# RWKV-style token mixing on eight cores: plain fp32 first projections, keys in PSUM, denominators first

## What was changed

The first layer norm's weight and bias are applied when the turned tokens are taken out of PSUM, and the first projections are plain fp32 products of them; keys are read by VectorE from PSUM. The statistics go by tile (0 and 1 together, 2, 3), and VectorE makes the first residual. The split of the kf weights comes early in ScalarE's and GpSimd's programs, and its load is issued before the gathers are waited for. All three denominator scans run ahead of the numerator scans; the inverse and the receptance are multiplied to a gain before the numerator sum is there. The bias columns of the first and second norm go; the second norm applies its bias ahead of the split. The diff is cut to the order of work:

```diff
+        turned_a, turned_b = (ps[:, 0], ps[:, 6]), (ps[:, 1], ps[:, 7])
+        key_a, key_s, value_a, value_rec_b, rec_a, swap_bank = (ps[:, n] for n in (2, 3, 4, 5, 6, 7))
+        dist_f = ps[:, 6]
+        keep_bank = [ps[:, 0], ps[:, 1], ps[:, 2]]
+        g_arg_bank, top_s, s_weight = ps[:, 3], ps[:, 7], ps[:, 3]
...
-            sp.dma_start(raw_qkv[:], w_qkv).then_inc(qkv_in, 16)
+            sp.dma_start(qkv_w[:], w_qkv).then_inc(qkv_in, 16)
             sp.dma_start(ident[:], ident_in_dram).then_inc(ident_in, 16)
+            sp.dma_start(raw_kf[:], w_kf).then_inc(kf_in, 16)
             sp.wait_ge(gathered[NT - 1], 16)
-            sp.dma_start(raw_kf[:], w_kf).then_inc(kf_in, 16)
...
             pool.wait_ge(pool_step, 1)
-            inv_sqrt("qkv0", 1)
-            inv_sqrt("qkv1", 1)
-            inv_sqrt("qkv0", 0)
-            inv_sqrt("qkv1", 0)
-            first_residual(0)
-            weigh_values(0)
-            first_residual(1)
-            weigh_values(2)
-            weigh_state(0, st_den, "F_den", 0)
-            weigh_values(1)
-            weigh_state(0, st_num, "F_num", 0)
-            weigh_state(0, st_den, "F_den", 1)
-            weigh_state(0, st_num, "F_num", 1)
-            weigh_centre(centre_a, "A_centre", vA, half(0))
-            weigh_centre(centre_s, "S_centre", vS, half(0))
-            weigh_centre(centre_a, "A_centre", vA, half(1))
-            weigh_state(1, st_den, "G_den", 1)
-            weigh_state(1, st_num, "G_num", 1)
+            first_inv_sqrt("tiles01")
+            first_inv_sqrt("tile2")
+            first_inv_sqrt("tile3")
             low_part(kf_w, raw_kf, kf_high, kf_low, 0)
             low_part(kf_w, raw_kf, kf_high, kf_low, 1)
+            weigh_values(0)
+            weigh_values(1)
+            weigh_state(0, st_den, "F_den")
+            weigh_values(2)
+            weigh_state(1, st_den, "G_den")
+            weigh_centre(centre_a, "A_centre", vA, slice(None))
+            weigh_state(0, st_num, "F_num")
+            weigh_centre(centre_s, "S_centre", vS, half(0))
+            weigh_state(1, st_num, "G_num", half(0))
...
             def decay_factors(s):
 
-                new, keep = new_in[:, s, :], keep_bank[s]
-                if s == 1:
-                    act.wait_ge(top_s_ready, 1)
+                d, new, keep = slot_distance(s), new_in[:, s, :], keep_bank[s]
                 act.wait_ge(d_ready, nth(DISTANCES, SLOTS[s]))
-                after(a.activation(new, dist[:, s, :], ACT.Relu))
+                new_done = step(a.activation(new, d, ACT.Relu))
+                keep_done = step(a.activation(keep, d, ACT.Relu, scale=-1.0))
+                act.wait_ge(act_step, new_done)
                 a.activation(new, new, ACT.Exp, scale=-1.0).then_inc(e_ready, 1)
-                after(a.activation(keep, dist[:, s, :], ACT.Relu, scale=-1.0))
+                act.wait_ge(act_step, keep_done)
                 a.activation(keep, keep, ACT.Exp, scale=-1.0).then_inc(e_ready, 1)
 
...
             a.activation(minus_eye[:], ident[:, 0:P], ACT.Identity, scale=-1.0).then_inc(minus_eye_ready, 1)
...
-            round_high("qkv0")
-            round_high("qkv1")
-            everything, low, up = slice(0, P), slice(0, CB), slice(CB, P)
-            take(kA[:], "kA", everything, bias_qkv)
-            take(kS[low, :], "kvB", low, bias_qkv)
-            take(kS[up, :], "kvB", low, bias_qkv, slice(None, None, -1))
+            low, up = slice(0, CB), slice(CB, P)
+            act.wait_ge(x_turned, 2)
+            affine(x_a[:, half(0)], turned_a[0][:, half(0)], slice(0, P), LN1_W).then_inc(xa_ready, 1)
+            affine(x_b[low, half(0)], turned_b[0][up, half(0)], up, LN1_W + 1).then_inc(xb_ready, 1)
+            affine(x_b[up, half_rev(0)], turned_b[0][up, half(0)], up, LN1_W + 1).then_inc(xr_ready, 1)
+            act.wait_ge(x_turned, 4)
+            affine(x_a[:, half(1)], turned_a[1][:, half(1)], slice(0, P), LN1_W).then_inc(xa_ready, 1)
+            act.wait_ge(kf_in, 16)
+            high_parts(kf_w, raw_kf, kf_high)
             decay_factors(0)
-            take(vA[:], "vA", everything, bias_qkv)
-            take(rA[:], "rA", everything, bias_half, func=ACT.Tanh, scale=0.5)
+            decay_factors(1)
+            act.wait_ge(value_filled, 1)
+            take(vA[:], value_a)
             decay_factors(2)
-            take(vS[low, :], "kvB", up, bias_qkv)
-            take(vS[up, :], "kvB", up, bias_qkv, slice(None, None, -1))
             weights("F")
-            decay_factors(1)
-            weights("S")
+            act.wait_ge(value_rec_filled, 1)
+            take(vS[low, :], value_rec_b[low])
+            take(vS[up, :], value_rec_b[low, ::-1])
             weights("G")
             weights("A_centre")
             weights("S_centre")
-            take(rB[low, :], "rB", low, bias_half, half(0), func=ACT.Tanh, scale=0.5)
-            take(rB[up, :], "rB", up, bias_half, half_rev(0), func=ACT.Tanh, scale=0.5)
+            weights("S")
+            act.wait_ge(rec_filled, 1)
+            take(rA[:], rec_a, func=ACT.Tanh, scale=0.5)
+            take(rB[low, :], value_rec_b[up, half(0)], func=ACT.Tanh, scale=0.5)
+            take(rB[up, :], value_rec_b[up, half_rev(0)], func=ACT.Tanh, scale=0.5)
             a.preload_act_table_set("natural_log_exp_and_others")
-            act.wait_ge(kf_in, 16)
-            high_part(kf_w, raw_kf, kf_high, 0)
+            invert("A")
             invert("B")
-            invert("A0")
-            invert("A1")
-            high_part(kf_w, raw_kf, kf_high, 1)
-            act.wait_ge(row_filled, 1)
-            act.wait_ge(rep_ready, 3)
-            after(a.activation(rf_bias[0:1, :], row_bank[0:1, 0:C], ACT.Identity))
-            a.activation(bias_kf[:], row_bank[:, C:C + NH], ACT.Identity).then_inc(kf_bias_ready, 1)
-            a.activation(rf_bias_h[32:33, :].bitcast(F32R), row_bank[32:33, 0:C], ACT.Identity)\
-                .then_inc(rf_row_high, 1)
+            act.wait_ge(z_ready, nth(NUMS, "B"))
+            a.activation(zB_rev[:], zB[:, ::-1], ACT.Identity).then_inc(zb_rev_ready, 1)
             a.preload_act_table_set("gelu_and_others")
-            round_high("mix0")
+            mix_activation_a(0)
...
+            def gain(name):
+
+                dve.wait_ge(taken_ready, nth(TAKEN, "rA" if name == "A" else "rB_rev"))
+                dve.wait_ge(inv_ready, nth(DENS, name))
+                dst, rec, inv = (gain_a, rA, inv_a) if name == "A" else (gain_b, rB, inv_b)
+                v.scalar_tensor_tensor(dst[:], rec[:], 1.0, inv[:], ALU.add, ALU.mult).then_inc(gain_ready, 1)
+
             def gate_values(name):
 
-                rec = rB[:] if name == "B" else rA[:, half(int(name[1]))]
-                dve.wait_ge(qkv_taken, nth(QKV_TAKEN, "rB_rev" if name == "B" else "rA"))
-                dve.wait_ge(num_filled, nth(SUMS, name))
-                v.scalar_tensor_tensor(gated(name), rec, 1.0, num_bank[name][:, 0:HT], ALU.add, ALU.mult)\
-                    .then_inc(y_ready, 1)
...
+                dve.wait_ge(gain_ready, nth(DENS, name[0]))
+                dve.wait_ge(num_filled, nth(NUMS, name))
+                v.tensor_tensor(dst, src, num_bank[name], ALU.mult).then_inc(z_ready, 1)
...
+            def mix_split(h):
+
+                c, low, up = half(h), slice(0, 64), slice(64, 128)
+                dve.wait_ge(t_filled, nth(LN, f"mix{h}"))
+                after(affine(mix_b[up, c], ln_banks()[1][up, c], up, LN2_W + 1))
+                v.tensor_copy(act_b[up, c], mix_b[up, c]).then_inc(mix_b_ready, 1)
...
-            keys, others = slice(0, 2 * P), slice(2 * P, QKV)
-            row_moments("qkv0")
-            low_parts(qkv_w, raw_qkv, qkv_high, qkv_low, keys)
-            row_moments("qkv1")
-            normalise("qkv0", h0)
-            normalise("qkv1", h0)
-            row_variances("qkv0")
-            row_variances("qkv1")
-            take_bias(1, slice(0, 2))
-            split_low("qkv0")
-            split_low("qkv1")
-            first_shift(0)
-            first_shift(1)
-            low_parts(qkv_w, raw_qkv, qkv_high, qkv_low, others)
+            read = []
+            for j in range(2):
+                dve.wait_ge(gathered[j], 16)
+                read.append(tile_statistics(h0, j))
+            for j in range(2):
+                last = tile_mean(0, j, read[j])
+            first_variances(0, slice(0, 2), last)
+            dve.wait_ge(gathered[2], 16)
+            first_variances(1, slice(0, 1), tile_mean(0, 2, tile_statistics(h0, 2)))
+            normalise_token(0)
+            normalise_token(1)
+            dve.wait_ge(gathered[3], 16)
+            first_variances(1, slice(1, 2), tile_mean(0, 3, tile_statistics(h0, 3)))
+            normalise_token(2)
+            first_residual(0)
+            first_residual(1)
+            normalise_token(3)
             dve.wait_ge(wu_ready, 2)
-            maxima(0)
+            dve.wait_ge(dve_step, edges)
```

(187 more changed lines are left out.)

478 lines of the change are left out of this document (205 added, 273 removed).

## The program it belongs to

```python
h = table[ids]                                  # one-hot product: a gather
x = layernorm(h); n = ln(x, ln1_w, ln1_b)
k, v, sr = n @ Wk_a.T, n @ Wv_a.T, sigmoid(n @ Wr_a.T)
# forward and backward scan over the tokens, w = decay / T, u = first / T
mm = max(m + w, k_t); e1 = exp(m + w - mm); e2 = exp(k_t - mm)
a, b, m = e1 * a + e2 * v_t, e1 * b + e2, mm    # yields (a, b, m) before the token
M = max(mf, mb, k + u); ef, eb, ec = exp(mf - M), exp(mb - M), exp(k + u - M)
y = (ef * af + eb * ab + ec * v) / (ef * bf + eb * bb + ec)
x = x + (sr * y) @ Wo_a.T
n = ln(x, ln2_w, ln2_b)
x = x + sigmoid(n @ Wr_f.T) * (relu(n @ Wk_f.T) ** 2 @ Wv_f.T)
h = h + x
h = h + gelu(layernorm(h) @ W_in.T + b_in) @ W_out
```

## The kernel as it stood

| what | value |
| --- | --- |
| three executions of the kernel | 88.39, 88.80 and 88.89 us, median 88.80 |
| span of the profiled execution, slowest core (6) | 86.3 us; it was not timed by itself, its own time lies within the three above |
| spans of all cores | 84.5 to 86.3 us |
| cores 2, 3, 5, 6 | 86.0 to 86.3 us, mean granted clock 0.980 |
| cores 0, 1, 4, 7 | 84.5 to 84.7 us, mean granted clock 1.000 |
| busy share PE / DVE / ACT / POOL | 87% / 63% / 51% / 46% |
| POOL power for the row statistics (L253) | 0.71 us for one |
| DVE normalise of one tile (L553) | 0.43 us |
| POOL product of 128x512 (L272) | 1.27 us for one |
| landing of one gathered tile after its issue | 2.5 us |

### Its profile

The page is one execution under the profiler, slowest core; times in us unless marked ns, Lnnn a source line. Parts: engine busy times, 40 slices in busy tenths (PEclk is TensorE's granted clock), DMA queues, the critical chain, the costliest instruction groups (busy, mean ns, idle before and its releaser), DMA issues.

```text
span 86.3 us, 1314 instructions; the slowest of 8 cores (84.5 to 86.3 us)
## 1 busy us (share of the span) xinstructions
PE 74.8 (87%) x448; PEld 65.7 (76%) x448; DVE 54.8 (63%) x139; ACT 44.2 (51%) x85; POOL 39.7 (46%) x45
## 2 busy tenths in 40 slices
PE   0499989999839829999699799999999999999980
PEld 0377947999528506788496499999999999999970
DVE  3744689898999999802979990977463954300120
ACT  5007017489990799921980798883022187273000
POOL 1287536740878389992083579699020030000000
PEclk9999999999999997599999999999999999999999
DMA  0771069999800000000000000000000000010111
GB/s 1 85 273 25 18 185 266 180 274 312 273 17 8 0 0 0 4 0 0 4 0 0 0 8 0 0 0 0 0 0 0 8 0 0 0 46 0 46 46 46
DMA packets 2214, 4.58 MB, mean 53 GB/s; under 512 B 593, under 2 KB 1427, under 8 KB 2208
## 3 DMA queue, kind: packets, MB, share of 16 engines
q1 hardware_dynamic: 2016, 4.40, 18.9%
q0 software_dynamic: 192, 0.10, 0.6%
HBM read 4.40 MB, written 0.39 MB: 56 GB/s over the span
## 4 chain that ended last, share of the span: by engine, by line
PE 66%; DVE 10%; ACT 9%; issue 6%; POOL 4%; DMA 2%; POOLq 0%; DVEq 0%; ACTq 0%
PE ps_o L941 14%; PE ps_t L898 9%; PE ps_c L840 5%; PE ps_t L941 5%; PE ps_c L836 4%; PE ps_c L837 3%; PE ps_o L840 3%; PE ps_c L831 3%; PE ps_c L834 3%; PE ps_c L832 3%; POOL ev L272 2%; PE ps_t L823 2%; DMA ids<-in_ids 2%; PE ps_c L898 2%; DVE act_b L564 2%
## 5 line engine op out<-in xcount | busy, mean ns | idle before, releaser
L253 POOL TENSOR_TENSOR rstd<-var_arg,minus_half 128x2 f32<-128x2 f32 x8 | 5.7, 714 | 14.4 <-DVE var_arg L526 12.0
L898 PE MATMUL ps_t<-still 128*128 128x512 f32 x20 | 7.6, 547 | 3.4 <-DVE still L714 3.4
L898 PEld LDWEIGHTS ps_t<-still 128*128 128x128 f32 x20 | 5.2, 272 | 4.6 <-DVE still L714 3.4
L941 PE MATMUL ps_o<-vf_w,work 128*128 128x192 f32 x48 | 8.3, 327 | 0.0
L424 ACT ACTIVATE work<-ps_c,vecs 128x256 f32<-128x256 f32 x12 | 5.7, 474 | 4.8 <-PE ps_c L837 3.5
L941 PEld LDWEIGHTS ps_o<-vf_w,work 128*128 128x128 f32 x48 | 7.7, 190 | 0.0
L304 POOL DMA_INDIRECT h<-in_table,rows x4 | 4.4, 1093 | 3.9 <-issue 3.9
L421 ACT ACTIVATE work<-ps_c,bias_kf 128x256 f32<-128x256 f32 x12 | 5.4, 471 | 0.9
L266 POOL TENSOR_TENSOR kf_w<-raw_kf,kf_w 128x768 fp32r<-128x768 f32 x2 | 3.8, 1888 | 3.8 <-ACT kf_w L352 3.8
L290 POOL TENSOR_SCALAR resid<-h,rstd,shift 128x192 f32<-128x192 f32 x4 | 4.9, 1243 | 1.2 <-DVE shift L702 1.2
L364 ACT ACTIVATE act_a<-ps_t,vecs 128x256 fp32r<-128x256 f32 x3 | 1.4, 474 | 7.2 <-PE ps_t L824 7.2
(11 more groups left out here) (209 smaller groups left out, 246.4 us busy)
## 6 DMA issues: line engine op xcount, KB each, us to landing
raw_kf<-in_w_kf SPq DMA_DIRECT2D x1, 768.0 KB, 4.6
raw_in<-in_w_in SPq DMA_DIRECT2D x1, 768.0 KB, 9.1
raw_qkv<-in_w_qkv SPq DMA_DIRECT2D x1, 640.0 KB, 5.0
vf_w<-in_w_vf SPq DMA_DIRECT2D x1, 576.0 KB, 11.0
out_w<-in_w_out SPq DMA_DIRECT2D x1, 576.0 KB, 12.1
out<-resid SPq DMA_DIRECT2D x4, 96.0 KB, 1.6
wo_w<-in_w_wo SPq DMA_DIRECT2D x1, 288.0 KB, 7.6
raw_rf<-in_w_rf SPq DMA_DIRECT2D x1, 192.0 KB, 6.5
```

The costliest lines, as they stand in the source:

```text
L253: g.tensor_tensor(rstd[:, e, k, :], var_arg[:, e, k, :], minus_half[:], ALU.pow)\
L898: mm(bank, still[:, 0:P], still[:], start=True, stop=True)
L941: ins = mm(o, hid[:, m, j * P:(j + 1) * P], w[:, m, :], start=(m == 0), stop=(m == NH - 1))
```

## Measured

New time over old: 1.079, so slower.

The changed kernel takes 95.44 us (95.32 to 95.67, four runs) against 88.84 us for the kernel before beside it: a ratio of 1.079, interval 1.073 to 1.086. It is 6.6 us slower, where 84.2 us was forecast.

A forecast was written before the change was run, and what follows sets the result against it. VectorE's scans and products bound the kernel up to the first attention output, TensorE after it; head 1.8, middle 1.2, tail 2 to 2.5 and small terms let about 4.6 us reach the end: 84.2 us, range 82.2 to 87.0.

The forecast's parts named there:

- The head: Start up to the first distance: that distance ends at 16.9 us instead of 18.7, a gain of 1.8.
- the earlier load of kf collides with the last gathers: Front of the kernel: the feed-forward weight load, issued earlier, meets the last gathered tiles; a loss of 0.3 us.
- the price of a plain fp32 product: Cost in the head of fp32 products: 0.44 us for 256 columns, 0.88 for two.
- Middle and tail: State products to gated halves: last state product near 35.1 us, gain 1.2; then a further 2 to 2.5 us.
- first gated half: Product of receptance, inverse and numerator sum for 256 tokens; ready near 37.7 us instead of 42.6.
- wait for the sums: Tail: VectorE's idle time for TensorE's sums shrinks from 4.11 us to about 1.
- The wait for the first inverse: Middle: VectorE waits about 1.2 us for it, since ScalarE is now nearly full.
- The mix stage: Mix normalisation after attention: four dependent VectorE steps instead of three, loss 0.4 us; TensorE bound as before from attention output.
- the gate's bias products: Behind the first gated half: the gate loses four bias products, a gain of 0.4 us.
- The clock: Granted at 0.86 of full between 30 and 42 us on the profiled core; this dip was counted unchanged.
- The other side: Four-pass keys and values and ScalarE's twelve serial decay passes delay numerators, half clock reaches sums: 89.5 us; slower 0.08.

## Looking back

### Why the prediction was wrong

**The main cause.** Two parts that the prediction priced at 0.3 and 0.4 us cost most, and the kernel became 6.6 us slower (95.44 against 88.84 us) where 4.6 us of gain were forecast. The early load of raw_kf, the first feed-forward weights, costs 4.4 us: with it put back behind the gathers alone, the kernel took 91.08 us instead of 95.44. The new split of the mix activations costs 6.3 us: with the old split alone (without the second norm's bias) it took 89.15 us. With both undone it took 84.25 us (again without that bias), against 88.9 us for the kernel before.

**The head (forecast: the first distance, VectorE's step behind the first key scan, ends at 16.9 us).** It ended at 24.5 us. The step that failed is "the earlier load of kf collides with the last gathers (loss 0.3)". The load ran against all four gathers, not the last ones, and a tile took 5.8 us from issue to landing instead of 2.5. TensorE then had 1.86 us of work between 8 and 14 us and its fp32 products began at half clock; and GpSimd's kf products, which the new order puts into the front, held VectorE's residuals at 2.16 us instead of 0.66 (on all eight cores of the changed kernel, on one of eight with the load alone put back). With the load put back and the old split the first distance ended at 19.0 us on the slowest core and at 17.6 to 18.0 us on the six with neither half clock nor this collision, so a part of the error is the forecast's own optimism on the rest of the head. One term of it is the price of a plain fp32 product, taken as 0.44 us for 256 columns from the products of the sums: those of the first projections follow one another in 0.63 us at full clock and in 1.15 us at half.

**Middle and tail (forecast: first gated half ready at 37.7 us, a wait of about 1 us).** VectorE's wait for the sums did fall from 4.11 to 1.04 us, as forecast. The forecast's terms don't give its 37.7, though: 42.6 less 1.2 in the middle and 2 to 2.5 in the tail is 38.9 to 39.4 us, and only with the head's 1.8, which the 1.2 already holds, do they come near it. With the load and the split undone the first gated half was ready at 38.4 us on the slowest core and at 35.8 to 36.3 us on the six undisturbed ones, so the gain of the new order was there and larger than those terms. The wait for the first inverse, forecast at 1.2 us, was 0.6 us or none. In the changed kernel the gain went into the late front: ready at 44.5 us.

**The mix stage (forecast: four dependent VectorE steps for three, 0.4 us, given back by the gate's bias products; from there on TensorE bound as before).** This is the step with the largest error. The stretch grew by 5.5 us on the slowest cores. The forecast counted the steps and took their durations as those of a free engine, and TensorE was not bound as before: it waited 4.3 us for the split instead of 0.43. The old steps read PSUM and kept 0.48 us beside a GpSimd product of 1.83 us; the new cast and subtractions have all their operands in SBUF and stood until that product was done: 1.42 us for the cast and 1.99 us for the 128x256 subtraction. With only GpSimd's two products (the low parts of the in_w weights) moved behind its squares they took 0.29 and 0.43 us and the kernel 91.15 us, so the collision and what follows it are the larger part of the 6.3 us: 2.7 us in the two steps, and the rest through the second fall of TensorE's clock, which no core had once the products were moved. With the load behind the gathers the same move gave 3.5 us, and the old split 3.3 more. The kernel before had a sign of it in the forecast's own rows: the product of 128x256 at 35.35 us took 0.94 us beside GpSimd, one of the same shape just ahead of it 0.48:

```profile
34.94 0.48 DVE L622 TENSOR_TENSOR st_den<-st_den,weight 128x256 f32<-128x256 f32 x1
```

The Trainium skill, "SBUF — State Buffer", section "SBUF: two separate sides", states that VectorE's instructions in a 2-port mode or (against a GpSimd instruction that reads SBUF) with two SBUF inputs share one port pair with GpSimd's, which whoever starts first holds for the whole instruction. These durations agree: the ends of the stopped steps lie 0.15 and 0.29 us behind the ends of the products, and where the subtraction started 0.05 us ahead of the product it kept 0.43 us.

**The clock (forecast: the dip counted unchanged).** It was not: the mean granted clock of the slowest core fell from 0.980 to 0.909. The first fall (0.50 from 14 to 24 us) followed 4.5 us without work, the second (0.69 from 60 to 64 us) TensorE's waits for the split. With the old split the clock stayed at 1.00 from 30 us on, on all cores. What a dip costs in the mix stage is seen with GpSimd's two products moved away: cores with one and without one differ by 1.6 us.

**The other side, as the prediction named it** (the fp32 products and ScalarE's chain hold back the numerators, half clock spreads into the sums, 89.5 us) was not the main way, and the result lies 5.9 us beyond it: with both parts undone the fp32 products and ScalarE's order are all still there, and the kernel takes 84.25 us. Half clock did come, but in the front, ahead of the sums. That 84.25 us is the number forecast for the whole change is in part chance, since the mix stage lost its bias there and the front gained more than forecast on most cores. The fastest kernel that keeps the bias (load late, GpSimd's products for in_w behind its squares) took 87.54 us, which is above the stated range of 82.2 to 87.0.

### What to carry to other kernels

Before a step is moved from PSUM to SBUF operands on VectorE, look at what GpSimd does at that time; a step of 0.3 us can take the rest of a GpSimd product, and moving the product only moves the collision unless its new place is checked too (2.39 us for a gain of 0.69 here). A weight load whose products start at 51 us does not belong ahead of the gathers on which everything waits: one line cost 4.4 us. When a forecast has a stretch in which TensorE will have little to do, price the next products at 1.2 GHz as well: here 4.5 us without work were followed by 0.50 from 14 to 24 us, and a later dip cost 1.6 us. Compare the eight cores of one execution: where one had a collision or a dip and another had not, their difference is its price.

### What the runs showed of the hardware

- One cast of 64x256 on VectorE took 0.30 us in the other half and 1.42 us when it met a GpSimd product of 1.83 us; two 128x192 residual steps took 0.66 us alone, 2.16 us behind one product and 3.67 us behind two (3.59 us). Subtractions of 128x256 and 64x256 on VectorE with a PSUM operand kept 0.48 and 0.49 us beside the same product.
- A 768 KB load issued ahead of the wait for four indirect gathers of 128x192 values took their median from issue to landing from 2.5 to 5.8 us on the slowest core (2.5 to 5.8 over the cores, 2.4 to 2.9 with the load late). The Trainium skill, "DMA: Bandwidth & Descriptors", section "Queues, rings and completion order", states that each DMA engine takes turns between queue rows packet by packet; the two times agree in direction.
- Removing half clock alone (36 warm products, clock 1.00 instead of 0.50 from 14 to 24 us) gave 0.5 us, as another wait of the same length stood behind it. With the kf products moved away it gave 1.7 us.
- With the old split the mix stretch was 13.7 to 13.8 us on each of sixteen cores. With the new one and GpSimd's products out of the way it was 15.2 to 15.4 us on the six cores of two kernels whose clock stayed at 1.00 and 16.5 to 17.0 us on the ten with a dip.
